# Toeplitz tiles half loaded and half copied on chip, single reversed tiles, stores in quarters

## The chip, the cores and the metric

The kernel runs on one core of one Trainium2 chip, as one launch. The metric is device time in microseconds, as the median of several executions. The core has a matrix engine (TensorE, PE in the rows), VectorE (DVE), ScalarE (ACT), GpSimd (POOL), a sync engine (SyncE, SP) that mostly issues DMAs, and 16 DMA engines. SBUF is the memory on the chip, 128 rows (partitions) of bytes; PSUM is the memory into which TensorE writes.

## The reference

An audio tower of five parts, one after another. Only the first two matter here:

```python
h = _L0_tok_ref(x, ...)                     # windows of 5 frames, linear, relu, batch norm: (64, 252, 128)
h = h + _L0_attn_ref(_layernorm(h), W_proj, W_filt)
h = h + _L0_ffn_ref(_layernorm(h), ...)     # mixture of experts, experts choose tokens
h = h + _L1_attn_ref(_layernorm(h), ...)    # retention
h = h + _L1_ffn_ref(_layernorm(h), ...)     # mixture of experts, one expert per token

def _L0_attn_ref(X, W_proj, W_filt):
    x = einsum('btw,wvs->btvs', X, W_proj)          # 4 projections per token
    f = einsum('tw,wvs->tvs', positions, W_filt)    # 3 filters as long as the sequence
    y = x[..., 0]
    for i in range(3):
        y = causal_convolution(y, f[..., i]) * x[..., i + 1]   # per channel, along the 252 tokens
    return y
```

Here B = 64 sequences, L = 252 tokens, F = 128 channels, all float32. The reference convolves by Fourier transforms; the kernel does it as matrix products with Toeplitz matrices.

## The kernel before, in words

The stages run one after another, each a block in which the five engines run their own instruction lists and meet at semaphores. `tdnn` computes the tokens and writes the filters, padded with zeros, to DRAM (`filt_dram`). `first_norm` normalises, keeps the residual in DRAM (`h0_dram`) and leaves the features in SBUF as `fm`, 128 channels by 64 x 252 tokens. `convolutions`, the stage that the change is about, writes its result to `att_dram`, which `attach_and_choose` reads.

`convolutions` makes two passes (`PASSES`, the loop over `g`) of 64 channels each (`WIDE`). A pass has two parts.

Projections (L449 to L459): 64 banks of PSUM, each of 4 matmuls (`QT`) over tiles of 126 tokens (`HALF`). TensorE takes a tile of `fm` as it is for the first 32 banks and with its tokens reversed for the other 32, since the convolution's direction alternates from stage to stage. GpSimd makes the reversed tiles, two at a time, in a ring of three pairs `rev` (L498 to L506). ScalarE copies each finished bank to `x` in SBUF (L484 to L492).

Convolutions (L461 to L478): 48 steps (`STEPS`), 16 for each of the 3 filters, 4 channels (`QC`) per step. For each channel TensorE multiplies the signals with two 126 x 126 blocks of the channel's Toeplitz matrix. Row p of that matrix is the padded filter shifted by p elements, so the tile `toep` is loaded from DRAM with a source pattern that advances one element per partition (L440), 126 rows of 252 elements for each of two channels; two such tiles per step, `TILES` = 96 per pass, in a ring of `TR` = 6. SyncE issues the load of tile m when the matmuls of tile m - 6 are done (`conv_done`, L441 and L442). VectorE multiplies each step's result with the next projection (L529), or, in the last 16 steps, writes the pass's output into `x` (L535).

Stores: GpSimd waits for 40 of the 48 products and stores the first 32 channels (L508 to L510, `STORES` = 2, `CG` = 32), then for all and stores the rest, and then tells ScalarE (`att_stored`) that this part of `x` may be written by the next pass, which ScalarE waits for at the 33rd bank (L488). SyncE loads `w_proj` (128 KB) at the start of each pass (L433), behind the last loads of `toep` of the pass before. The matmuls are in float32; the trace shows two records, a weight load and a matmul each, for every matmul of the code.

## Time and profile before

| | us |
|---|---|
| median of 3 executions | 1779.67 (1779.06 to 1786.36) |
| the profiled execution | 1787.49 |
| its span in the trace | 1785.8 |
| PE, DVE, ACT, POOL busy | 1554.3, 909.9, 766.4, 720.6 |
| `convolutions` in the span | from 143 to 483 |

The rows below are from this one profiled execution. Starts are microseconds from the start of the span. In the order of time, a row gives start, length, engine, line, operation, what it writes and reads, and how many alike follow each other; in square brackets stands the idle time ahead of it and what ended it. SPq and POOLq are the queues in which an engine issues DMAs. A matmul's record is longer than the distance to the next, since matmuls overlap.

### The profile page before, as it was taken

The numbers are of one execution on the slowest core, as the hardware profiler recorded it, in microseconds if no ns is written. First come the engines' busy times: TensorE is split into PE (matmuls) and PEld (weight loads), VectorE is DVE, ScalarE is ACT, GpSimd is POOL, SyncE is SP. The second block draws the span as 40 slices with busy tenths as digits, with TensorE's granted clock in tenths as the row PEclk, the third lists the DMA queues.
The fourth block names the chain that finished last, engine by engine and source line by source line (L and its number), as shares of the span: only waits on it lengthen the run. The fifth ranks groups of instructions, "written<-read, shape, count | busy, mean of one in ns | idle before, by whom it ended". The sixth has DMA issues, their size and how long they took to land. (4 is left out here: it accounts for less than half of the span.)

```text
span 1785.8 us, 43098 instructions
## 1 busy us (share of the span) xinstructions
PE 1554.3 (87%) x13365; PEld 1244.8 (70%) x13366; DVE 909.9 (51%) x2816; ACT 766.4 (43%) x1490; POOL 720.6 (40%) x1082
## 2 busy tenths in 40 slices
PE   8678998999647649999999969999999982999999
PEld 5468988998646627887778745556555551999998
DVE  3781134023358853555555547777777773333333
ACT  7665400620055423333333226667666751444443
POOL 0351500230044367766666521655555565111111
PEclk9757999999865569999999989999999995999999
DMA  6331298259786621111111020111111112333333
GB/s 163 110 104 50 76 238 250 85 136 238 234 240 194 184 75 52 53 46 47 46 45 46 9 113 25 38 38 45 41 41 35 46 39 73 98 103 102 101 103 95
DMA packets 178262, 171.98 MB, mean 96 GB/s; under 512 B 34522, under 2 KB 164300, under 8 KB 176616
## 3 DMA queue, kind: packets, MB, share of 16 engines
q1 hardware_dynamic: 162584, 136.96, 26.9%
q0 software_dynamic: 15552, 33.33, 6.2%
q8 instruction: 81, 1.33, 0.3%
q14 instruction: 45, 0.37, 0.1%
HBM read 117.28 MB, written 52.93 MB: 95 GB/s over the span
## 5 line engine op out<-in xcount | busy, mean ns | idle before, releaser
L895 POOL DMA_INDIRECT xs_f<-xn_dram,rows x240 | 228.3, 951 | 113.7 <-issue 67.5
L1821 ACT ACTIVATE hid_i<-p_ui,b1e 128x256 f32<-128x256 f32 x280 | 117.6, 471 | 177.2 <-PE p_ui L1774 175.5
L1559 DVE TENSOR_TENSOR probs_g<-p_sc,decay 126x1008 f32<-126x1008 f32 x128 | 153.7, 1201 | 63.3 <-PE p_sc L1326 62.2
L476 PE MATMUL p_c<-x_buf,toep 126*126 126x128 f32 x768 | 159.6, 290 | 21.9 <-DMA toep<-filt_dram 19.3
L1515 POOL DMA_INDIRECT xs_dram<-xs,idx x128 | 128.9, 1007 | 84.6 <-DVE idx L1627 45.0
L529 DVE TENSOR_TENSOR x_buf<-p_c,x_buf 126x512 f32<-126x512 f32 x64 | 44.3, 692 | 214.8 <-PE p_c L477 214.8
L477 PE MATMUL p_c<-x_buf,toep 126*126 126x128 f32 x768 | 149.9, 277 | 0.0
L492 ACT ACTIVATE x_buf<-p_p 126x512 f32<-126x512 f32 x128 | 79.0, 617 | 153.1 <-PE p_p L455 153.1
L1020 ACT ACTIVATE hid<-p,b 128x512 f32<-128x512 f32 x128 | 88.0, 687 | 127.3 <-PE p L951 126.3
L476 PEld LDWEIGHTS p_c<-x_buf,toep 126*126 126x126 f32 x768 | 117.3, 193 | 32.2 <-issue 22.2
L1785 PE MATMUL p_yi<-w,hid_i 128*128 x1120 | 138.3, 277 | 0.5
L1774 PE MATMUL p_ui<-xt_i,w1e 128*128 128x256 f32 x560 | 134.4, 383 | 1.6 <-issue 1.6
L1785 PEld LDWEIGHTS p_yi<-w,hid_i 128*128 128x128 f32 x1120 | 130.5, 192 | 3.9 <-issue 3.1
L707 ACT ACTIVATE xn_d<-h,lbi_d,lrs_d 126x128 f32<-126x128 f32 x128 | 52.7, 482 | 175.7 <-POOL lbi_d L736 175.7
L962 PEld LDWEIGHTS p<-w,hid 128*64 128x64 f32 x2048 | 111.1, 137 | 23.6 <-ACT hid L1020 17.4
L975 PE MATMUL p_of<-y_f,back 128*126 128x128 f32 x1024 | 120.4, 276 | 6.0 <-DVE h L1062 3.3
L951 PE MATMUL p<-xg,w 128*128 128x512 f32 x256 | 118.3, 606 | 5.4 <-ACT xg L1010 3.8
L975 PEld LDWEIGHTS p_of<-y_f,back 128*126 128x126 f32 x1024 | 116.7, 191 | 7.7 <-issue 4.7
L962 PE MATMUL p<-w,hid 128*64 128x128 f32 x2048 | 118.9, 274 | 0.0
L477 PEld LDWEIGHTS p_c<-x_buf,toep 126*126 126x126 f32 x768 | 117.7, 193 | 0.0
L1774 PEld LDWEIGHTS p_ui<-xt_i,w1e 128*128 128x128 f32 x560 | 102.1, 192 | 13.5 <-issue 1.3
L1751 POOL COPY b1e<-b 128x4 f32 x70 | 13.0, 186 | 217.3 <-ACT hid_i L1821 210.8
(233 smaller groups left out, 3048.9 us busy)
## 6 DMA issues: line engine op xcount, KB each, us to landing
toep<-filt_dram SPq DMA_DIRECT2D x192, 248.1 KB
xs_i<-xs_dram SPq DMA_DIRECT2D x70, 128.0 KB, 2.0
h_i<-h_dram SPq DMA_DIRECT2D x70, 128.0 KB, 2.0
out<-res SPq DMA_DIRECT2D x70, 128.0 KB, 1.7
h_dram<-ht SPq DMA_DIRECT2D x32, 252.0 KB
att_dram<-x_buf POOLq DMA_DIRECT2D x4, 2016.0 KB, 11.3
h<-h_dram SPq DMA_DIRECT2D x16, 504.0 KB
att<-att_dram SPq DMA_DIRECT2D x64, 126.0 KB
```

The costliest lines, as they stand in the source:

```text
L476: pe.matmul(to, near, x[:, o, :, p, ch * B:(ch + 1) * B], start=True, stop=False)
L477: m = pe.matmul(to, far, x_blocks[:, 0:y0 + 1:y0, :], start=False, stop=True)
L895: pool.indirect_dma_start(xs[:, c % 2, b, :], None, xn_dram[:, :], bass.IndirectOffsetOnAxis(ap=rows[:, p, b * EP + c:b * EP + c + 1], axi ...
L951: pe.matmul(p_1[(c * 4 + j) % 3][:, 0:G * SLOTS], w1[:, 2 * c + e, f * F:(f + 1) * F], xg[:, c % 2, :, e * SLOTS:(e + 1) * SLOTS], start=T ...
L962: m = pe.matmul(p_2[half][e * SLOTS:(e + 1) * SLOTS, b * F:(b + 1) * F], hid[:, c % 2, e, f, half * G // 2 + b, :], w2[:, 2 * c + e, f, :] ...
L975: m = pe.matmul(p_o[0:HALF, (b * 2 + half) * F:(b * 2 + half + 1) * F], back[:, c % 2, b, e, half * HALF:(half + 1) * HALF], y[:, p, e, 2 ...
L1020: act.activation(hid[:, c % 2, e, f, :, :], p_1[(c * 4 + j) % 3][:, 0:G * SLOTS].rearrange("f (b s) -> f b s", b=G), ACT.Gelu, bias=b1[:, ...
L1515: pool.indirect_dma_start(xs_dram[:, :], bass.IndirectOffsetOnAxis(ap=idx[:, w, j:j + 1], axis=0), xs[:, w, j * F:(j + 1) * F], None).then ...
L1559: dve.tensor_tensor(probs[:, n % 2, :, :].rearrange("t (r p) x -> t r (p x)", p=2), p_s[0:HALF, :, 0:2 * HALF], decay[:, :, :].rearrange(" ...
L1774: m = pe.matmul(p_u[u][c // 2][:, c % 2 * RB:(c % 2 + 1) * RB], w1e[:, u, c * F:(c + 1) * F], xt[:, u, :], start=True, stop=True)
L1785: m = pe.matmul(p_y[u][:, r * F:(r + 1) * F], hid[:, u, c, r * 128:(r + 1) * 128], w2[:, bass.ds(e * (CH * F) + c * F, F)], start=(c == 0) ...
L1821: m = act.activation(hid[:, u, c, :], p_u[u][c // 2][:, c % 2 * RB:(c % 2 + 1) * RB], ACT.Relu, bias=b1e[:, u, c:c + 1])
```

## The change

It touches `convolutions` and what is allocated and loaded around it.

Toeplitz tiles: one slot of the ring `toep` now belongs to a step, that is to four channels, and there are `TR` = 3 slots. Two loads fill it. The low one writes partitions 0 to 63 for the step's first two channels, rows of 252 + 64 = 316 elements; the high one writes partitions 64 to 127 for the other two, to another place in the row. Since row p + 64 is row p shifted by 64 elements, the missing rows are in the loaded ones: ScalarE copies 64 rows up for the first two channels (`raised`), GpSimd copies 64 rows down for the other two (`lowered`). TensorE waits for these copies instead of the loads. SyncE issues the low load when the first half of the step three before is done, and the high one when its second half is.

Reversed features: `rev` is four single tiles, one for each matmul of a bank. VectorE fills tiles 0 and 2 (`reverse`), GpSimd 1 and 3. Tile j is filled for bank q when matmul j of bank q - 1 is done (`rev_used`; for the last tile `proj_done`).

Stores: each of the two stores of a pass is made as four. Those of pass 0 are issued by GpSimd after the third bank of pass 1. In pass 1 the first is issued behind GpSimd's copy of step 42 and 40 products, the second at the end.

`w_proj` is loaded for pass 0 during `first_norm` and for pass 1 in the middle of pass 0. The loop over the passes is unrolled on SyncE and GpSimd. `ident` is no longer held in SBUF through `convolutions` and is loaded again at the start of `attach_and_choose`.

```diff
@@ first_norm
+        w_in = k.sem("w_in_b")
...
         def _(sp):
+            sp.dma_start(w_proj[:, :, :], d["w_proj"][:, 0, :, :]).then_inc(w_in, 16)
             with sp.Fori(0, NQ // U) as i:
...
+            sp.wait_ge(w_in, 16)
@@ convolutions
     ctx = ExitStack()
     with ctx:
-        RR = 3
-        w_proj = k.sb(ctx, "w_proj", [F, 2, 2 * WIDE])
+        TR = 3
+        SHIFT = 64
+        FROM = (0, L + SHIFT)
         x_buf = k.sb(ctx, "x_buf", [HALF, B + 8 * WIDE * B])
         x = x_buf[:, B:].rearrange("t (o h p n) -> t o h p n", o=2, h=2, p=2)
         x_blocks = x_buf[:, :].rearrange("t (k b) -> t k b", b=B)
-        toep = k.sb(ctx, "toep", [HALF, TR, 2, L])
-        rev = k.sb(ctx, "rev", [F, RR, 2, HALF])
+        toep = k.sb(ctx, "toep", [128, TR, 2, 2 * L + SHIFT])
+        rev = k.sb(ctx, "rev", [F, QT, HALF])
         p_p = [k.ps(ctx, f"p_p{r}") for r in range(4)]
         p_c = [k.ps(ctx, f"p_c{r}") for r in range(4)]
         BANKS = 2 * NQ
         NW = WIDE // QC
         STEPS = STAGES * NW
-        TILES = 2 * STEPS
         STORES = WIDE // CG
+        CHUNKS = 4
+        PIECE = CG * B // CHUNKS
         w_in = k.sem("w_in")
-        toep_in = [k.sem(f"toep_in{r}") for r in range(TR)]
+        low_in = [k.sem(f"low_in{r}") for r in range(TR)]
+        high_in = [k.sem(f"high_in{r}") for r in range(TR)]
+        raised = k.sem("raised")
+        lowered = k.sem("lowered")
         zeros_set = k.sem("zeros_set")
-        rev_ready = k.sem("rev_ready")
-        first_used = k.sem("first_used")
+        rev_ready = [k.sem(f"rev_ready{v}") for v in range(2)]
+        rev_used = k.sem("rev_used")
         proj_done = k.sem("proj_done")
         proj_copied = k.sem("proj_copied")
         conv_done = k.sem("conv_done")
@@ -426,20 +436,38 @@
             return s % 2, s // 2
+        def reverse(eng, g, q, j):
+            if q == 0:
+                eng.wait_ge(proj_done, g * BANKS + NQ // 2)
+            elif j == QT - 1:
+                eng.wait_ge(proj_done, g * BANKS + NQ + q)
+            else:
+                eng.wait_ge(rev_used, g * ((QT - 1) * NQ) + (QT - 1) * (q - 1) + j + 1)
+            apart(eng)
+            at = (q * QT + j) * HALF
+            eng.tensor_copy(rev[:, j, :], fm[:, at:at + HALF][:, ::-1]).then_inc(rev_ready[j % 2], 1)
         @block.sync
         def _(sp):
-            with sp.Fori(0, PASSES) as g:
-                sp.wait_ge(proj_copied, g * BANKS + 4)
-                sp.dma_start(w_proj[:, :, :], d["w_proj"][:, bass.ds(g, 1), :, :].rearrange("f g o n -> f (g o) n")).then_inc(w_in, 16)
-                for m in range(TILES):
-                    s, c = m // (2 * NW), (m % (2 * NW)) * 2
+            for g in range(PASSES):
+                for m in range(STEPS):
+                    s, c = m // NW, (m % NW) * QC
                     kind, first = ((0, 1), (1, 0), (0, 1))[s]
-                    at = filt_dram.ap().rearrange("r s c t -> (r s c t)")[
-                        bass.ds(g * (WIDE * PAD) + ((kind * STAGES + s) * F + c) * PAD + first, 1)]
-                    src = bass.AP(at.tensor, at.offset, [[1, HALF], [PAD, 2], [1, L]])
-                    sp.wait_ge(conv_done, g * TILES + m + 1)
-                    sp.dma_start(toep[:, m % TR, :, :], src).then_inc(toep_in[m % TR], 16)
+                    if g + 1 < PASSES and m == STEPS // 2:
+                        sp.wait_ge(proj_copied, (g + 1) * BANKS + 4)
+                        sp.dma_start(w_proj[:, :, :], d["w_proj"][:, g + 1, :, :]).then_inc(w_in, 16)
+                    def rows(c):
+                        at = filt_dram.ap().rearrange("r s c t -> (r s c t)")[
+                            bass.ds(g * (WIDE * PAD) + ((kind * STAGES + s) * F + c) * PAD + first, 1)]
+                        return bass.AP(at.tensor, at.offset, [[1, SHIFT], [PAD, 2], [1, L + SHIFT]])
+                    since(sp, conv_done, 2 * (g * STEPS + m - TR) + 1)
+                    sp.dma_start(toep[0:SHIFT, m % TR, :, 0:L + SHIFT], rows(c)).then_inc(low_in[m % TR], 16)
+                    since(sp, conv_done, 2 * (g * STEPS + m - TR) + 2)
+                    sp.dma_start(toep[SHIFT:128, m % TR, :, L:2 * L + SHIFT], rows(c + 2)).then_inc(high_in[m % TR], 16)
+            sp.wait_ge(w_in, 16 * PASSES)
         @block.tensor
         def _(pe):
@@ -449,13 +477,13 @@
                 for n, (o, q) in enumerate(banks()):
                     pe.wait_ge(proj_copied, g * BANKS + n + 1)
                     for j in range(QT):
-                        if o == 0 and j % 2 == 0:
-                            pe.wait_ge(rev_ready, g * (2 * NQ) + 2 * q + j // 2 + 1)
-                        tile = fm[:, (q * QT + j) * HALF:(q * QT + j + 1) * HALF] if o else rev[:, (2 * q + j // 2) % RR, j % 2, :]
+                        if o == 0:
+                            pe.wait_ge(rev_ready[j % 2], g * (2 * NQ) + 2 * q + j // 2 + 1)
+                        tile = fm[:, (q * QT + j) * HALF:(q * QT + j + 1) * HALF] if o else rev[:, j, :]
                         m = pe.matmul(p_p[n % 4][0:HALF, j * 2 * WIDE:(j + 1) * 2 * WIDE], tile,
                                       w_proj[:, o, :], start=True, stop=True)
-                        if o == 0 and j == 1:
-                            m.then_inc(first_used, 1)
+                        if o == 0 and j < QT - 1:
+                            m.then_inc(rev_used, 1)
                     m.then_inc(proj_done, 1)
                 pe.wait_ge(proj_copied, g * BANKS + BANKS + 4)
                 for n in range(STEPS):
@@ -464,11 +492,10 @@
                     pe.wait_ge(prod_done, g * STEPS + n + 1)
                     for t in range(2):
-                        r = 2 * n + t
-                        pe.wait_ge(toep_in[r % TR], g * (16 * TILES // TR) + 16 * (r // TR) + 16)
+                        pe.wait_ge((raised, lowered)[t], g * STEPS + n + 1)
                         for c in range(2):
                             ch = q * QC + 2 * t + c
-                            tt = toep[:, r % TR, c, :]
+                            tt = toep[0:HALF, n % TR, c, FROM[t]:FROM[t] + L]
                             near, far = (tt[:, HALF:L], tt[:, 0:HALF]) if s % 2 else (tt[:, 0:HALF], tt[:, HALF:L])
                             to = p_c[n % 4][0:HALF, (2 * t + c) * 2 * B:(2 * t + c + 1) * 2 * B]
@@ -490,38 +517,59 @@
                     dst = x[:, o, :, :, :].rearrange("t h p (c b) -> t h (p c) b", b=B)[:, :, :, 2 * q:2 * q + 2]
                     src = p_p[n % 4][0:HALF, :].rearrange("t (b h k) -> t h k b", b=2, h=2)
                     act.activation(dst, src, ACT.Copy).then_inc(proj_copied, 1)
+                for m in range(STEPS):
+                    act.wait_ge(low_in[m % TR], g * (16 * STEPS // TR) + 16 * (m // TR) + 16)
+                    act.activation(toep[SHIFT:128, m % TR, :, 0:L], toep[0:SHIFT, m % TR, :, SHIFT:SHIFT + L], ACT.Copy).then_inc(raised, 1)
         @block.gpsimd
         def _(pool):
             pool.sem_inc(att_stored, 1)
-            with pool.Fori(0, PASSES) as g:
-                for r in range(2 * NQ):
-                    if r < RR:
-                        pool.wait_ge(proj_done, g * BANKS + NQ // 2)
-                    elif (r - RR) % 2:
-                        pool.wait_ge(proj_done, g * BANKS + NQ + (r - RR) // 2 + 1)
-                    else:
-                        pool.wait_ge(first_used, g * NQ + (r - RR) // 2 + 1)
+            def store(g, v):
+                for c in range(CHUNKS):
+                    to = att_dram[bass.ds(g * STORES + v, 1), :, :, c * PIECE:(c + 1) * PIECE].rearrange("o t h n -> (o t) h n")
+                    pool.dma_start(to, x[:, 0, :, 0, v * CG * B + c * PIECE:v * CG * B + (c + 1) * PIECE]).then_inc(att_out[v], 16)
+            for g in range(PASSES):
+                if g > 0:
+                    pool.wait_ge(prod_done, g * STEPS + 4)
+                    pool.wait_ge(proj_done, g * BANKS + 3)
+                    for v in range(STORES):
+                        store(g - 1, v)
+                    for v in range(STORES):
+                        pool.wait_ge(att_out[v], 16 * CHUNKS * g)
+                        pool.sem_inc(att_stored, 1)
+                if g > 0:
+                    pool.wait_ge(lowered, g * STEPS)
+                for q in range(NQ):
+                    for j in (1, 3):
+                        reverse(pool, g, q, j)
+                pool.wait_ge(rev_ready[1], (g + 1) * (2 * NQ))
+                for m in range(STEPS):
+                    pool.wait_ge(high_in[m % TR], g * (16 * STEPS // TR) + 16 * (m // TR) + 16)
                     apart(pool)
-                    pool.tensor_copy(rev[:, r % RR, :, :], fm[:, r * 2 * HALF:(r + 1) * 2 * HALF].rearrange("f (j t) -> f j t", j=2)[:, :, ::-1]).then_inc(rev_ready, 1)
-                for v in range(STORES):
-                    pool.wait_ge(prod_done, g * STEPS + STEPS - (STORES - 1 - v) * (CG // QC) + 4)
-                    pool.dma_start(att_dram[bass.ds(g * STORES + v, 1), :, :, :].rearrange("o t h n -> (o t) h n"),
-                                   x[:, 0, :, 0, v * CG * B:(v + 1) * CG * B]).then_inc(att_out[v], 16)
-                for v in range(STORES):
-                    pool.wait_ge(att_out[v], g * 16 + 16)
-                    pool.sem_inc(att_stored, 1)
+                    pool.tensor_copy(toep[0:SHIFT, m % TR, :, FROM[1]:FROM[1] + L], toep[SHIFT:128, m % TR, :, L:2 * L]).then_inc(lowered, 1)
+                    if g == PASSES - 1 and m == STEPS - CG // QC + TR - 1:
+                        pool.wait_ge(prod_done, g * STEPS + STEPS - CG // QC + 4)
+                        store(g, 0)
+            pool.wait_ge(prod_done, PASSES * STEPS + 4)
+            store(PASSES - 1, STORES - 1)
+            for v in range(STORES):
+                pool.wait_ge(att_out[v], 16 * CHUNKS * PASSES)
         @block.vector
         def _(dve):
-            dve.sem_inc(conv_done, TR)
             dve.sem_inc(prod_done, 4)
+            dve.sem_inc(w_in, 16)
             with dve.Fori(0, PASSES) as g:
+                for q in range(NQ):
+                    for j in (0, 2):
+                        reverse(dve, g, q, j)
                 for n in range(STEPS):
                     s, q = n // NW, n % NW
                     o, p = place(s + 1)
-                    dve.wait_ge(conv_done, g * TILES + 2 * n + 2 + TR)
+                    dve.wait_ge(conv_done, g * (2 * STEPS) + 2 * n + 2)
                     nxt = x[:, o, :, p, q * QC * B:(q + 1) * QC * B]
                     y = p_c[n % 4][0:HALF, :].rearrange("t (c h b) -> t h c b", c=QC, h=2)
                     if s < STAGES - 1:
@@ attach_and_choose
         def _(sp):
+            sp.dma_start(ident[:, :], d["ident"]).then_inc(consts, 16)
             sp.dma_start(wg0[:, :], d["wg0"]).then_inc(consts, 16)
...
-            pe.wait_ge(consts, 16)
+            pe.wait_ge(consts, 32)
@@ audio_tower
-        ident = k.sb(top, "ident", [128, 128])
         small = k.sb(top, "small", [128, 9])
         bn = k.sb(top, "bn", [128, 2])
         front = ExitStack()
         with front:
             fm = k.sb(front, "fm", [F, TOK])
-            tdnn(nc, k, d, ident, small, bn, fm, filt_dram)
-            first_norm(nc, k, d, ident, bn, fm, h0_dram)
-            convolutions(nc, k, d, fm, filt_dram, att_dram)
+            w_proj = k.sb(front, "w_proj", [F, 2, 2 * WIDE])
+            early = ExitStack()
+            with early:
+                ident = k.sb(early, "ident_e", [128, 128])
+                tdnn(nc, k, d, ident, small, bn, fm, filt_dram)
+                first_norm(nc, k, d, ident, bn, fm, w_proj, h0_dram)
+            convolutions(nc, k, d, fm, w_proj, filt_dram, att_dram)
         k.clear_sems()
+        ident = k.sb(top, "ident", [128, 128])
         h = k.sb(top, "h", [HALF, NT * F])
         norm_h = (k.sb(top, "lmv_h", [HALF, NT, 2]), k.sb(top, "lrs_h", [HALF, NT]), k.sb(top, "lbi_h", [HALF, NT]))
         kept = (k.sb(top, "wq", [F, F]), k.sb(top, "wk", [F, F]), k.sb(top, "wv", [F, F]), k.sb(top, "wg_r", [F, F]),
```

## Rows read from the trace of the kernel before

**Rows 1.** Stretches of 20 us: busy us (instructions) of each engine, clock, DMA

```profile
core 0: us, PE busy (x) PEld busy (x) DVE busy (x) ACT busy (x) POOL busy (x), PEclk, DMA share, GB/s
240.00:260.00 20.00, 19.37 (x149) 17.81 (x150) 6.18 (x10) 0.00 (x0) 0.00 (x0) 1.00 0.96 238
340.00:360.00 20.00, 20.00 (x182) 20.00 (x182) 0.00 (x0) 13.81 (x23) 12.39 (x32) 1.00 0.01 2
```

**Rows 2.** TensorE's waits, 143 to 483: us in total, times, longest

```profile
PE p_c L476 <- DMA toep<-filt_dram: 19.3, 18, 5.2
```

**Rows 3.** Order of time, start of the convolutions of pass 0

```profile
206.01 0.60 ACT L492 ACTIVATE x_buf<-p_p 126x512 f32<-126x512 f32 x1 [0.26 <-PE p_p L455]
206.88 0.48 PE L476 MATMUL p_c<-x_buf,toep 126*126 126x128 f32 x2 [0.90 <-ACT x_buf L492]
...
208.19 7.55 SPq L442 DMA_DIRECT2D toep<-filt_dram  x9
```

**Rows 4.** Order of time, end of pass 0 and start of pass 1

```profile
291.68 0.95 POOL L509 DMA_DIRECT2D att_dram<-x_buf  x1 [86.49 <-DVE x_buf L535]
...
303.52 0.76 PE L476 MATMUL p_c<-x_buf,toep 126*126 126x128 f32 x2 [5.24 <-DMA toep<-filt_dram]
304.07 0.64 PE L477 MATMUL p_c<-x_buf,toep 126*126 126x128 f32 x2
304.50 0.63 PE L476 MATMUL p_c<-x_buf,toep 126*126 126x128 f32 x2
...
308.77 0.42 PE L476 MATMUL p_c<-x_buf,toep 126*126 126x128 f32 x2
...
311.36 0.37 SPq L433 DMA_DIRECT2D w_proj<-in_w_proj  x1
...
315.41 4.77 PE L455 MATMUL p_p<-w_proj,fm 128*126 128x128 f32 x26 [2.04 <-DMA w_proj<-in_w_proj]
```

**Rows 5.** Order of time, convolutions of pass 1

```profile
375.06 0.48 PE L476 MATMUL p_c<-x_buf,toep 126*126 126x128 f32 x2 [0.90 <-ACT x_buf L492]
...
459.55 0.72 POOL L509 DMA_DIRECT2D att_dram<-x_buf  x1 [86.18 <-DVE x_buf L535]
...
471.15 0.76 PE L476 MATMUL p_c<-x_buf,toep 126*126 126x128 f32 x2 [5.03 <-DMA toep<-filt_dram]
...
480.43 0.38 PE L477 MATMUL p_c<-x_buf,toep 126*126 126x128 f32 x2
```

**Rows 6.** DMA view of 230 to 280 us: packets, and the loads issued

```profile
DMA packets 12660, 12.16 MB, mean 243 GB/s; under 512 B 668, under 2 KB 12654, under 8 KB 12654
...
toep<-filt_dram SPq DMA_DIRECT2D x48, 248.1 KB
```

**Rows 7.** Order of time, start of the stage `convolutions`

```profile
143.30 0.38 SPq L433 DMA_DIRECT2D w_proj<-in_w_proj  x1
...
145.64 6.54 PE L455 MATMUL p_p<-w_proj,fm 128*126 128x128 f32 x30 [3.62 <-DMA w_proj<-in_w_proj]
```

**Rows 8.** DMA view of 621 to 627 us, 40 slices, and what was issued

```profile
GB/s 0 0 133 225 225 232 246 222 191 218 203 175 134 27 7 7 101 77 146 207 191 236 283 280 283 171 79 24 7 0 0 0 0 300 137 0 0 0 0 0
...
b<-in_b SPq DMA_DIRECT2D x2, 128.0 KB
```

**Rows 9.** DMA issues of the page: count, KB each, median us to landing

```profile
xs_i<-xs_dram SPq DMA_DIRECT2D x70, 128.0 KB, 2.0
...
att_dram<-x_buf POOLq DMA_DIRECT2D x4, 2016.0 KB, 11.3
```

**Rows 10.** Order of time, TensorE begins on reversed tiles, GpSimd refills the first

```profile
176.88 0.49 PE L455 MATMUL p_p<-w_proj,rev 128*126 128x128 f32 x3
...
177.61 0.40 POOL L506 COPY rev<-fm 128x252 f32<-128x252 f32 x1 [13.43 <-PE p_p L455]
```

**Rows 11.** ScalarE by line and shape: busy us, mean ns

```profile
L328 ACT ACTIVATE hn<-fm,bn 128x504 f32 x28 | 22.3, 797 | 0.0
```

**Rows 12.** GpSimd by line and shape: busy us, mean ns

```profile
L506 POOL COPY rev<-fm 128x252 f32<-128x252 f32 x128 | 50.4, 397 | 72.6 <-PE p_p L455 66.7
L1752 POOL COPY w1e<-w 128x512 f32 x70 | 42.6, 609 | 0.0
```

**Rows 13.** VectorE by line and shape: busy us, mean ns

```profile
L1045 DVE TENSOR_SCALAR back<-token,slot_token,slot_gate 128x252 f32<-128x252 f32 x256 | 85.8, 408 | 1.1
```

5 lines of the change are left out of this document (2 added, 3 removed).

## The prediction

> **What bounds the kernel now.** I read the stretches of 20 us first, then the wait groups, then the order of time at the seams of the stage. The change touches one stage, the convolutions, 143 to 483 us of the span; what follows only starts when it is over. In its projections TensorE is the bound: 182 matmul records in 20 us, 0.110 us each, with the DMA engines idle [rows 1]. A bank of four matmuls is 8 records, 0.88 us; a step of the convolution (four channels) is 16 records, 1.76 us if TensorE sets the pace. It doesn't: in the convolution only 149 records fit into 20 us while the DMA engines are 96% busy at 238 GB/s [rows 1]. The wait group shows little of this (19.3 us behind loads of toep) [rows 2], since the lost time is mostly small gaps that count as busy. So I take it from the seams. Pass 0 convolves from 206.88 [rows 3] to 315.41 [rows 4]: 108.5 us. Pass 1 from 375.06 to 480.81, where the last record ends [rows 5]: 105.7 us. The store on GpSimd that waits for product 40 begins 84.8 and 84.5 us in [rows 4, 5]: 2.1 us per step. Two loads are 508 kB a step, and 12.16 MB took 50 us [rows 6], so 508 / 243 = 2.09 us: the DMA engines set the pace. The last 8 steps of pass 0 then take some 22.5 us, not 17: the store of 2 MB shares the engines, TensorE waits 5.24 us, comes back at half clock (records 0.21 apart until 308.8), and w_proj adds 2.04 us at the end [rows 4]. Pass 1 shows the same two waits, 5.03 us at 471.15 and, ahead of pass 0, 3.62 us for w_proj [rows 5, 7].
>
> **Part 1, loads halved.** A step now loads 2 x 64 rows x 2 channels x 1264 B = 324 kB instead of 508. At 243 GB/s that is 1.33 us, under 1.76: TensorE should set the pace. One load in the trace writes 64 rows as well (b2 of the mixture, L658, 512 B pieces, two loads): there bins of 0.15 us reach 283 GB/s [rows 8], so half the rows doesn't mean half the rate. The Trainium skill, "SBUF — State Buffer", sections on the port swizzle and "Can I just issue two DMAs to hit both halves?", says the opposite: rows 0 to 63 reach 8 of 16 ports, 196 GB/s at 1 MiB against 328 for all rows, and two transfers into the two halves gain 6%. By the 196 GB/s of the Trainium skill the step would load in 1.65 us, still under 1.76 but with a tenth of the cover; what it changes is the chance of rival C. The row is above its figure, so the trace does not agree.
>
> **Part 2, the ring with a copy in it.** A half is free when its half step ends, and is needed 2.5 steps = 4.40 us later. Its load is issued 1.31 us after the step's first matmul, so 0.43 after its half step [rows 3]. 128 KB land 2.0 us from issue [rows 9]; 158 KB take some 0.2 more. The copy waits 0.13 (as GpSimd does behind a matmul, 177.48 to 177.61 [rows 10]) and takes: ScalarE at most 0.80 us (504 elements, SBUF to SBUF, with scale and bias [rows 11]); GpSimd 0.60 (252 elements 0.397, 512 0.609 [rows 12]: 0.82 ns per element). Then 0.27 us until a matmul starts, as at 206.61 to 206.88 [rows 3]. Sum 0.43 + 2.2 + 0.13 + 0.80 + 0.27 = 3.8 us, 0.6 under 4.40. Both copies fit in a step (0.80 and 0.60 of 1.76). VectorE's products are unchanged and read PSUM. So 48 steps at 1.76 = 84.5 us. Bounds for the pace: 1.76, and 2.0 if the load lands 0.7 us later than taken (3 steps per loop of 5.3 + 0.7).
>
> **Part 3, the seams.** Pass 0: from 108.5 to 84.5 us, -24.0; its store has moved behind the pass, its w_proj load into the middle of it, ahead of toep loads on SP, where 128 KB cost 0.5 us of transfer with 0.4 us per step to spare. Pass 1: from 105.7 to 84.5 plus what its first store costs. That store now is four pieces of 504 KB. 2.06 MB and the six step loads still to come, 1.94 MB, take 16.5 us at 243 GB/s against 14.1 for 8 steps: a stall of 2.4, I take 3 (bounds 0 and the 8.4 us that pass 0 shows over 14.1). While GpSimd builds four stores (4 x 0.72 to 0.95 [rows 4, 5]) its next copy of toep is queued behind them; that copy is needed 2.5 steps, 4.4 us, after the store's product, so hidden, barely. -18.2. Start of pass 1: 315.41 to 375.06 is 59.7 us for 64 banks that need 56.3 + 0.9; the rest is half clock after the wait. TensorE now arrives warm: -2.4. Start of pass 0: w_proj comes during the stage before, TensorE can start right after 143.3 instead of 145.64 [rows 7]: -2.3. Each convolution now begins behind one copy on ScalarE, queued after its last projection copy: 2 x 0.85 = +1.7. At the start of pass 1 GpSimd issues 8 stores and waits for them: 4.13 MB and three slots (0.97 MB) at 243 GB/s are 21 us, from 3 us in; ScalarE needs them at bank 32, 28 us in, and the reversals begin there too. Nothing, with 4 us of cover. The last store (11.3 us to landing [rows 9]) still stands ahead of the next stage; in pieces I take no change (bounds -1 to +3). ident, 64 KB ahead of the next stage's loads: +0.3.
>
> **Part 4, reversed features.** Before, three double tiles let GpSimd run ahead. Now each of the four tiles is single: read by matmul j of a bank, refilled, read by matmul j of the next, 0.88 us later. The loop on GpSimd: records at 0 and 0.11, end at 0.38; +0.13 to the copy; copy of 126 elements 0.29 (by 0.82 ns from [rows 12]); then 0.05 to 0.27 to the matmul, whose weights also take their 0.10 ahead of it. That is 0.95 to 1.07 us against 0.88. VectorE's is alike: 252 elements take 0.408 us [rows 13], so 126 take some 0.28. I take 0.96: 64 banks x 0.08 = +5.1 (bounds 0 and 16).
>
> **Sum.** -24.0 - 18.2 - 2.4 - 2.3 + 1.7 + 0.3 + 5.1 = -39.8 us. From the profiled execution's 1787.5 (span 1785.8 and 1.7 around it) that is 1747.7; the median of the three runs is 7.8 lower, 1779.7, and the same saving gives 1740.
>
> **Rivals.** A, the ring paces: pace 1.95 for landing later under load (w_proj took 2.0 us longer than its own transfer behind a queue of loads: 311.36 to 315.41 [rows 4]). 96 x 0.19 = +18: 1758. Against it: the queue is now a third empty. B, the reversals pace: if VectorE and GpSimd can't copy at once, a bank needs four copies one after another, 2 x 0.28 + 2 x 0.29 = 1.14 us and more; 64 x 0.26 = 16.6 in place of 5.1: 1752. For it: nothing in the trace shows these two copying side by side. The Trainium skill, "SBUF — State Buffer", section "Who interferes with whom", says that a VectorE copy within SBUF in its two-port mode and any GpSimd operation exclude each other; the mode would also halve VectorE's time per element, which the 0.408 us for 252 elements of a one-input operation [rows 13] don't show. C, slower than before: loads of 64 rows run at half of this kernel's 243 GB/s, as they would if half the rows were half the lanes. A step then loads in 2.66 us, 96 x 0.90 = +86: 1826. It decides from 2.18 us per step (148 GB/s): there the stage costs what it does now. [rows 8] speak against it. The page of the Trainium skill named under part 1 speaks for a part of it. D, better: reversals hidden and no stall at the store, 1732. E, the change doesn't do what it says: the loads are limited by their number, 4 us of loop each, not by bytes; then the pace stays near 2.1, and only the seams are gained: -39.8 + 96 x 0.34 = -7: 1773.
>
> **Chances.** Forecast (within 5 us of 1740) 0.43, D 0.12, B 0.17, A 0.16, E 0.05, C 0.07. The range takes in D with a little of the last store's gain below and A together with part of B above: 1728 to 1768. A measurement of this kernel tells 0.5%, 9 us, from no change: faster 0.87, within 0.05, slower 0.08.
>
> **What would show it.** Right: step pitch on VectorE 1.76 in mid pass; DMA busy about 0.65; no wait of TensorE for w_proj; TensorE's clock full from the first banks of pass 0 until the store of pass 1; TensorE waiting for rev by 0.1 us per bank in the second half of the projections. Wrong: TensorE waiting for the copies of toep (A, C, E, told apart by the pitch and the DMA share), copies on GpSimd or VectorE longer than 0.3 us in the projections (B), a gap at bank 32 of pass 1 (stores late).

## The result, and the profile after

Six runs of each kernel: before 1784.61 us in the median (1779.06 to 1787.17), changed 1772.02 (1769.32 to 1773.49), ratio 0.9931 with a 95% interval of 0.9912 to 0.9949. The change makes the kernel some 0.7% faster, where 2.2% were forecast. The profiled execution took 1769.32 us with a span of 1767.5, 18.2 less than before.

The two traces, cut at the same marks as the forecast. A mark is the first projection, the first convolution matmul or the last record of a pass; "first sum" is VectorE's first sum in the next stage, which was at 498.80 us before and is at 480.54 now.

| stretch, us | before | changed | measured | forecast |
|---|---|---|---|---|
| start of the span to the first projection | 145.64 | 143.43 | -2.2 | -2.3 |
| projections of pass 0, entry copy included | 61.24 | 63.55 | +2.3 | +3.4 |
| convolutions of pass 0, to pass 1's first projection | 108.53 | 93.55 | -15.0 | -24.0 |
| projections of pass 1 | 59.65 | 61.01 | +1.4 | +1.0 |
| convolutions of pass 1 | 105.75 | 96.91 | -8.8 | -18.2 |
| last record to the first sum | 17.99 | 22.09 | +4.1 | +0.3 |
| from there to the end of the span | 1287.0 | 1287.0 | 0 | 0 |
| sum | | | -18.2 | -39.8 |

The two stretches of 20 us of [rows 1], now (same columns):

```profile
240.00:260.00 20.00, 18.02 (x159) 17.50 (x158) 6.91 (x10) 6.31 (x11) 6.06 (x10) 1.00 0.67 169
340.00:360.00 20.00, 20.00 (x167) 19.87 (x165) 9.07 (x40) 12.86 (x21) 12.28 (x42) 1.00 0.00 1
```

The DMA engines are busy 0.67 in place of 0.96, about as forecast, and still TensorE gets 159 records into 20 us and not 182. The projections on reversed tiles, in the second line, lose a little too: 167 in place of 182. TensorE's waits in the stage, 143 to 483 us (total, times, longest), against [rows 2]:

```profile
PE p_c L503 <- POOL toep L551: 7.8, 9, 3.7
PE p_c L503 <- ACT toep L522: 6.0, 5, 1.4
PE p_p L483 <- issue: 2.6, 1, 2.6
PE p_p L483 <- DVE x_buf L562: 1.5, 1, 1.5
```

Both copies of toep are now waited for, which the prediction named as a sign against it. They are not slow themselves. From the groups of lines, and the issues with KB and median us to landing:

```profile
L522 ACT ACTIVATE toep<-toep 64x504 f32<-64x504 f32 x96 | 59.3, 621 | 124.4 <-DMA toep<-filt_dram 124.4
L551 POOL COPY toep<-toep 64x504 f32<-64x504 f32 x96 | 58.6, 617 | 126.3 <-DMA toep<-filt_dram 126.0
...
toep<-filt_dram SPq DMA_DIRECT2D x192, 158.0 KB, 3.3
att_dram<-x_buf POOLq DMA_DIRECT2D x16, 504.0 KB, 8.0
```

Each takes 0.62 us and waits for its load; a load lands 3.3 us from its issue. The order of time around one late load:

```profile
234.48 0.57 SPq L467 DMA_DIRECT2D toep<-filt_dram  x1
236.24 0.57 SPq L467 DMA_DIRECT2D toep<-filt_dram  x1
237.69 0.62 ACT L522 ACTIVATE toep<-toep 64x504 f32<-64x504 f32 x1 [1.09 <-DMA toep<-filt_dram]
241.19 0.62 ACT L522 ACTIVATE toep<-toep 64x504 f32<-64x504 f32 x1 [2.88 <-DMA toep<-filt_dram]
241.96 0.46 PE L503 MATMUL p_c<-x_buf,toep 126*126 126x128 f32 x2 [1.35 <-ACT toep L522]
```

The load issued at 234.48 is copied at 237.69, 3.2 us later; the next one, issued at 236.24, only at 241.19, 4.95 us later, and TensorE stands 1.35 us. VectorE's products show that this is the pattern: of the 47 intervals between the products of pass 0, 36 are 1.75 to 1.80 us, TensorE's own pace; 11 are longer (up to 3.34) and together hold all of the 6.2 us by which the 47 exceed full pace.

The way round the ring can be read one load at a time as well: from the end of the half step that frees a half slot to the end of the copy into it, and the 0.15 us to the matmul. For the 90 half loads of pass 0 behind the first three slots it is 4.2 us in the median, 28 of them are above the 4.40 us that three slots allow, and the longest is 5.7. SP issues each 0.02 us after the half is free (in the median), and a copy starts at most 0.12 us behind its landing.

The end of both passes:

```profile
297.54 0.38 PE L504 MATMUL p_c<-x_buf,toep 126*126 126x128 f32 x2
300.53 1.69 PE L483 MATMUL p_p<-w_proj,fm 128*126 128x128 f32 x13 [2.61 <-issue]
...
440.42 3.02 POOL L531 DMA_DIRECT2D att_dram<-x_buf  x4
441.70 0.57 SPq L469 DMA_DIRECT2D toep<-filt_dram  x1
441.71 1.05 DVE L583 TENSOR_TENSOR x_buf<-p_c,x_buf 126x256 f32<-126x256 f32 x2 [1.04 <-PE p_c L504]
442.80 1.79 POOL L551 COPY toep<-toep 64x504 f32<-64x504 f32 x2
444.11 0.48 PE L503 MATMUL p_c<-x_buf,toep 126*126 126x128 f32 x2 [1.55 <-POOL toep L551]
446.16 3.39 SPq L467 DMA_DIRECT2D toep<-filt_dram  x1
450.93 0.61 POOL L551 COPY toep<-toep 64x504 f32<-64x504 f32 x1 [6.34 <-DMA toep<-filt_dram]
451.59 0.48 PE L503 MATMUL p_c<-x_buf,toep 126*126 126x128 f32 x2 [3.70 <-POOL toep L551]
452.77 1.04 DVE L583 TENSOR_TENSOR x_buf<-p_c,x_buf 126x256 f32<-126x256 f32 x2 [4.68 <-PE p_c L504]
458.49 1.02 DVE L583 TENSOR_TENSOR x_buf<-p_c,x_buf 126x256 f32<-126x256 f32 x2 [0.70 <-PE p_c L504]
459.81 3.02 POOL L531 DMA_DIRECT2D att_dram<-x_buf  x4 [4.33 <-DVE x_buf L583]
472.78 0.37 SPq L678 DMA_DIRECT2D ident<-in_ident  x1
480.54 0.76 DVE L806 TENSOR_TENSOR h<-att,h 126x256 f32<-126x256 f32 x2 [21.03 <-DMA att<-att_dram]
```

Between the passes TensorE no longer waits for w_proj, but stands 2.61 us with nothing to wait for. Around the store at 440.42 the last 7 intervals of pass 1 take 20.7 us (437.80 to 458.49) for 12.3 at full pace. TensorE stands twice in them. The first time, 1.55 us, it waits for a copy whose load had landed at 441.69, while GpSimd was issuing the four stores; the copy starts at 442.80. The second time, 3.70 us, the load itself is late: issued at 441.70, it landed at 450.81, 9.1 us later. Behind that the granted clock is 0.51 from 453.0 to 456.5 us, and one step takes 3.7 us in place of 1.76. The store also held SP, which spent 3.39 us on the issue at 446.16. Behind the last product the next stage begins 14.3 us later (458.49 to 472.78).

### The profile page after: what moved, and what is told of

Same layout as the page of the kernel before. It is cut to its first block and busy times, and to the rows that moved or that the text cites. A ratio compares the mean times of both kernels' runs of the same rounds, so it can differ in the third digit from the quotient of the medians.

```text
span 1767.5 us, 43023 instructions
## 1 busy us (share of the span) xinstructions
PE 1544.6 (87%) x13365; PEld 1240.5 (70%) x13366; DVE 938.9 (53%) x2944; ACT 825.9 (47%) x1586; POOL 776.2 (44%) x1190
## 5 line engine op out<-in xcount | busy, mean ns | idle before, releaser
L503 PE MATMUL p_c<-x_buf,toep 126*126 126x128 f32 x768 | 150.4, 278 | 14.4 <-POOL toep L551 7.8
L504 PE MATMUL p_c<-x_buf,toep 126*126 126x128 f32 x768 | 148.0, 274 | 0.0
L503 PEld LDWEIGHTS p_c<-x_buf,toep 126*126 126x126 f32 x768 | 115.4, 190 | 18.2 <-POOL toep L551 10.4
L522 ACT ACTIVATE toep<-toep 64x504 f32<-64x504 f32 x96 | 59.3, 621 | 124.4 <-DMA toep<-filt_dram 124.4
L504 PEld LDWEIGHTS p_c<-x_buf,toep 126*126 126x126 f32 x768 | 115.8, 190 | 0.0
L551 POOL COPY toep<-toep 64x504 f32<-64x504 f32 x96 | 58.6, 617 | 126.3 <-DMA toep<-filt_dram 126.0
```

The costliest lines, as they stand in the source:

```text
L503: pe.matmul(to, near, x[:, o, :, p, ch * B:(ch + 1) * B], start=True, stop=False)
L504: m = pe.matmul(to, far, x_blocks[:, 0:y0 + 1:y0, :], start=False, stop=True)
```

## The experiments

Edits are to the changed kernel if not said otherwise. For every run the 47 intervals between products in a pass are read off VectorE's rows (82.7 us at full pace). An interval is late above 1.85 us, and the excess is what the late ones have over 1.76 together. A ratio is to the kernel before, run beside it, with its 95% interval.

### Is it the reloading?

e1_no_reload: nothing is loaded into toep after the first three slots; both copies stay, paced by the steps.

```
+ if g or m >= TR: continue            # no reload
- act.wait_ge(low_in[m % TR], ...)     + act.wait_ge(conv_done, ...)
- pool.wait_ge(high_in[m % TR], ...)   + pool.wait_ge(conv_done, ...)
```

> Leaves out every load of toep but those of the first three slots; both copies of each step are still made, now held by the matmuls that free the slot (so most Toeplitz tiles hold old filters). After the change the convolutions took 90.9 us (pass 0) and 96.7 us (pass 1) where 48 steps of TensorE are 84.5. Theory (ring): a half load lands 3.3 us after its issue where I took 2.2, which leaves the loop of three slots no slack, and every late landing goes straight to TensorE. Then without the loads both passes take 84.5 to 85.5 us, no stall near the store, and the kernel takes about 1754 us. Rival (copies): the copies on ScalarE and GpSimd with their semaphores hold TensorE; then the pitch stays near 1.87, pass 0 near 90, and only the stall near the store goes: about 1766 us.

Measured: 1747.14 us, ratio 0.9788 (0.9742 to 0.9834). Both passes ran their 47 intervals in 82.7 us. The stretch 240 to 260 us of this run:

```profile
240.00:260.00 20.00, 20.00 (x184) 20.00 (x184) 7.67 (x12) 7.14 (x12) 6.64 (x11) 1.00 0.01 2
```

With all 192 copies in place TensorE is never late. So the copies alone cost nothing (in the way round, behind a load, their 0.62 us still count), and the whole loss inside the convolutions comes with the loads: 6.2 us in pass 0 and 12.2 in pass 1, store included. The time came out 7 us below the theory's 1754. The two profiled executions differ by 22 us, of which the convolutions hold 19.2; the rest is not explained.

### Partitions, bytes or pieces?

e7_rows64 and e7_rows128: every reload carries 126 KB, once as 64 rows x 2 channels, once as 128 rows x 1 channel. Either leaves part of the tiles unloaded, so both compute something else.

```
rows64:  toep[0:SHIFT, slot, :, 0:L]    from [[1, SHIFT], [PAD, 2], [1, L]]
rows128: toep[:, slot, 0:1, 0:L]        from [[1, 128], [PAD, 1], [1, L]]
```

> Behind the first three slots each half load brings rows of 252 instead of 316 elements, still into 64 partitions, two channels, 128 pieces (so 64 columns of each copy are old). 126 KB instead of 158. It is the control of the next run. Theory (ring): landing is mostly fixed, so 3.3 us falls to 3.1 or 3.2 and the gaps of TensorE shrink by some 2 us per pass: about 1768. If the rate of bytes were what makes it late, landing falls by a fifth, to 2.7, and the time by 8: 1764.

> The same bytes and the same 128 pieces of 252 elements per half load as the run before it, but into all 128 partitions and one channel (so the second channel of each pair and part of the copies is old). Theory that half the partitions are the slow part: the issue on SP takes 0.35 us instead of 0.57, a load lands after some 2.2 us instead of 3.1, and TensorE runs at 1.76 per step: 84.5 to 85.5 us per pass and about 1758 in all. Rival: pieces and bytes alone decide; then landing and time equal those of the run with 64 rows within 0.2 us and 2 us.

Measured: 1766.39 us (0.9911, 0.9879 to 0.9943) and 1766.51 (0.9892, 0.9844 to 0.994). The landing (min/median/max) of each:

```profile
L474 SPq DMA_DIRECT2D toep<-filt_dram x93: 573/574/1921, 206.3 to 439.8; - x93
DMA to landing us min/median/max: 2.8/3.0/8.6
```

```profile
L474 SPq DMA_DIRECT2D toep<-filt_dram x93: 319/320/1362, 207.9 to 445.3; - x93
DMA to landing us min/median/max: 2.8/3.1/8.6
```

All partitions or half of them: 3.0 against 3.1 us, and the same time, as the rival said. A fifth fewer bytes saves 0.2 to 0.3 us of landing. Pass 0's excess is 2.6 and 4.1 us where it was 6.2; but the traces that have three slots and the unchanged loads in pass 0 range from 3.8 to 8.3, so only the 2.6 stands apart. What half the partitions do cost is the issue on SP, 574 ns against 320, for the same bytes; SP has room for two of them in 1.76 us.

### How long is the way round, and is it its middle or its spread?

e10_two_slots: `TR = 3` becomes `TR = 2`. e11_four_slots: in pass 1 a fourth slot, in the space of fm, which nobody reads once the projections are done. e8_deep9: nine such slots. Core of the last two, which also write TensorE's and ScalarE's two passes out:

```
+ deep = fm[:, 0:MORE * 2 * (2 * L + SHIFT)].rearrange("f (r c l) -> f r c l", r=MORE, c=2)
+ if g and m == TR: sp.wait_ge(proj_done, PASSES * BANKS)    # then reuse MORE + TR steps back
- if g == PASSES - 1 and m == STEPS - CG // QC + TR - 1: (wait for the product) store(g, 0)
+ (the same store behind GpSimd's last copy)
```

> The changed kernel with two slots in the Toeplitz ring and not three. With three, a half of a slot has 2.5 steps (4.40 us at 1.76) from its last use to its next; with two it has 1.5, so the way round is 1.5 times the interval between products and can be read off. Theory M, the middle of the way round is itself too long for three slots (over 4.40 us, the landing 3.3 us in place of 2.2): the interval comes out at 2.95 to 3.1 us, 96 steps cost 2.95 - 1.87 = 1.08 us or more each, and the time is 1772 + 104 = 1876 to 1890. Theory S, its middle still fits (4.1 to 4.3 us) and what costs is its spread, a load that lands at 4 to 9 us every few steps: interval 2.7 to 2.9, time 1852 to 1870. The forecast's sum of 3.8 us would give 2.55 and 1838.

> As the run with nine more slots in pass 1, but with one more (four in all, the fourth in the space of fm; first store of pass 1 after the last copy, TensorE and ScalarE written out). A half then has 3.5 steps, 6.16 us, from use to use. Theory, as for the two slots: what the ring lacks is 0.3 to 1 us in most steps, so one slot more is enough for the pace: pass 1's 47 intervals take 83 to 85 us, with one load in a while that is later than 6.16 us, and the time is within 2 us of the nine slots' 1753.0. Rival, the depth works by loading far ahead in the projections' wake, so that one slot gives only part of it: 88 to 92 us, 1759 to 1763.

> The changed kernel with nine more slots of the Toeplitz ring in pass 1, in the space of the features fm, which nobody reads once pass 1's projections are done (twelve slots in all; pass 0 keeps three); the first store of pass 1 is issued by GpSimd after its last copy; TensorE and ScalarE have the two passes written out. Theory P, the way round the ring (landing 3.3 us and what stands behind it) sets the pace and the stalls around the store, and neither the copies nor the bandwidth do: pass 1's 47 intervals between products come down from 94.9 to 82.7 us (1.76 each) as in the run that reloads nothing, with all loads and copies in place; with TensorE's jump gone, 1772.0 - 12.2 - 2.6 = 1757.2. Rival Q, transfers into 64 partitions, or the two copies, cannot sustain one step in 1.76 us: a deep ring only delays it, pass 1 stays at 1.85 per step or more, and the time at 1768 or above.

Two slots: 1840.56 us, ratio 1.0301 (1.0273 to 1.0328). The expectation's formula was wrong: a half is freed 0.88 us into its step, so with slots r and interval p it has r x p - 0.88, not (r - 0.5) x p; the two agree only at full pace. Pass 0's 47 intervals took 122.06 us, 2.60 each, so the way round was 2 x 2.60 - 0.88 = 4.3 us in the mean. By the same formula theory M (4.40 or more) asks for 2.64 or more, theory S (4.1 to 4.3) for 2.49 to 2.59, the forecast's 3.8 for 2.34. It is S at its upper end. Read one load at a time, as above, pass 0's way round is shorter still, 4.0 us in the median and 4.6 at most: a step needs the later of its two halves, which the formula puts down to one. So the middle fits into 4.40. Of the spread this run says nothing, since no load of its pass 0 landed later than 3.7 us; with three slots, where loads follow one another more closely, the latest took 4.9. All three expected times (1838 and more) rested on the wrong formula, and the one nearest to 1840.56 is the forecast's by luck.

Four slots: 1754.34 us (0.9819, 0.9792 to 0.9845); nine more: 1752.98 (0.9821, 0.9795 to 0.9846). In both, pass 1's 47 intervals take 82.72 us: not one is late. TensorE's waits between 355 and 450 us with four slots, and with twelve, are one row each, the entry copy:

```profile
PE p_c L518 <- ACT toep L538: 1.4, 1, 1.4
```

Pass 0 of the same two runs, still on three slots, has 8 and 11 late intervals and 6.9 and 8.3 us of excess. One slot more, worth 1.76 us, is enough; the rival (depth works by loading far ahead) is out. Not all of pass 1's 12.2 us is the slot's, though, since both runs also move the first store behind the last copy. In the first 40 intervals, ahead of that store, the changed kernel exceeds full pace by 3.8 us, and that is the slot's alone; for the last 7 the next section has the store moved without the slot. No run had a fourth slot with the store left where it was.

The twelve-slot run also bears on the rate into 64 partitions. Its stretch while the deep slots fill:

```profile
372.00:382.00 10.00, 10.00 (x94) 10.00 (x93) 3.89 (x6) 3.76 (x7) 4.12 (x7) 1.00 1.09 239
```

These are loads into half the partitions, several under way at once into both halves, at 239 GB/s; before, 126 rows at a time moved at 238 [rows 1]. The pieces are 1264 B here and were 1008 B there, so what is alike is the rate of bytes, not of pieces. The rate of loads into one half alone isn't measured by any run.

### The store inside pass 1, and the quarters

e6_store_late: the first store of pass 1 goes out with the last. e3_whole_stores: `CHUNKS = 4` becomes 1.

> The changed kernel with the first store of pass 1 issued only after the last product, together with the last one. Theory C, the hole behind product 41 (20.7 us for the last 7 intervals, where 12.3 is full pace) is this store: its 2 MB share the DMA engines with the loads, which land at 6 to 10 us, and GpSimd's copy stands behind its issue. Without it the last 7 intervals take 12.3 to 13.5 us (-7.5), but 4 MB move after the last product in place of 2, at the 270 to 280 GB/s of the quarters, +7.3: time 1771 to 1773, unchanged. Rival R, the hole is the ring's (it would come without the store): the 7 intervals keep 16 us or more, and the time is 1779.

> The changed kernel with each store to att_dram again one transfer of 2016 KB, not four of 504 KB; nothing else moves. Theory P, the quarters cost time at the end: GpSimd spends 3.02 us issuing four pieces, of which the first 0.75 is enough, and its copies of Toeplitz tiles stand behind them in pass 1; after the last product the next stage began 14.5 us later where it was 11.5 before the change. By P the end falls back to 11.5 to 12.5 (-2.5) and the hole around 440 us shrinks by 1 to 2: 1772.0 - 3.5 to -4.5 = 1768. Rival Q, the quarters do no harm and the end is longer because two stores of 2016 KB are now under way at once (the first is issued at 440 and not at 460): then the time stays within 1 us of 1772, and the hole around 440 us keeps its 5 to 8 us.

Store late: 1773.93 us (0.9932, 0.991 to 0.9954), unchanged as C said. The last 7 intervals fall from 20.7 to 13.7 us, and from the last product to the first sum it is 29.4 us where it was 22.0: what the hole cost, the end takes back. So 7.0 us of the hole are the store's, and 1.4 come without it. With twelve slots (the store is issued at 431.18, after the last copy) neither is paid: the 7 intervals take 12.3.

Whole stores: 1769.49 us (0.9912, 0.9882 to 0.9942), not told from the changed kernel in the sum. In the trace the end is 18.2 us long and not 22.0, so P is right on that. It is right on the hole too: with GpSimd's issue down to 0.71 us the 7 intervals take 19.0 us, 1.7 less, which is the size of the 1.55 us wait behind the four issues; in the six traces with quarters, three slots and loads of 158 KB they take 20.4 to 21.6. The larger part of the hole stays and is not the issue's. The last store in stretches of 2 us (end of each row: clock, DMA share, GB/s), in quarters and whole:

```profile
462.00:464.00 2.00, 0.00 (x0) 0.00 (x0) 0.00 (x0) 0.00 (x0) 0.83 (x2) 0.82 0.98 283
464.00:466.00 2.00, 0.00 (x0) 0.00 (x0) 0.00 (x0) 0.00 (x0) 0.00 (x0) 0.50 0.97 252
466.00:468.00 2.00, 0.00 (x0) 0.00 (x0) 0.00 (x0) 0.00 (x0) 0.00 (x0) 0.50 0.85 279
468.00:470.00 2.00, 0.00 (x0) 0.00 (x0) 0.00 (x0) 0.00 (x0) 0.00 (x0) 0.50 0.25 94
```

```profile
464.00:466.00 2.00, 0.00 (x0) 0.00 (x0) 0.00 (x0) 0.00 (x0) 0.00 (x0) 0.50 0.92 340
466.00:468.00 2.00, 0.00 (x0) 0.00 (x0) 0.00 (x0) 0.00 (x0) 0.00 (x0) 0.50 0.89 348
468.00:470.00 2.00, 0.00 (x0) 0.00 (x0) 0.00 (x0) 0.00 (x0) 0.00 (x0) 0.50 0.70 287
```

The same 2 MB move at 340 to 348 GB/s whole and at 252 to 283 in quarters. From the first issue to the last landing it is 8.1 us against 10.3, so the store itself holds 2.2 of the 3.8 us; the rest lies behind its landing and is not explained.

### The seams and the reversed tiles

e4_pe_unrolled: TensorE's `with pe.Fori(0, PASSES) as g` becomes `for g in range(PASSES)`. e5_seams: the kernel before, with w_proj loaded in the stage ahead and in the middle of pass 0. e2_rev_once: only the first group's four tiles of a pass are reversed and all banks read them (part of the work is left out).

> The changed kernel with TensorE's loop over the two passes written out twice (the other engines as they are). Theory P: the 2.61 us in which TensorE stood between pass 0's last product matmul and pass 1's first projection, with nothing that it waited for in the trace ([2.61 <-issue]), is the jump back at the end of its loop, which the wait for w_proj hid before the change; without the jump it falls below 0.5 and the time to 1772.0 - 2.3 = 1769.7. Rival Q: it is not the jump but the fetching of code that has not run for 150 us, or a wait that the trace does not show: the gap stays at 2 to 3 us and the time at 1772.

> The kernel before with one part of the change alone: w_proj has its own place, its first half is loaded in the stage ahead and the second in the middle of pass 0; ring, reversal and stores as before. The prediction put 2.3 us on the start of the stage and 2.0 on the start of pass 1. Theory P: both come, 1786.0 - 4.3 = 1781.7. Rival Q: at pass 1 TensorE's jump back takes 2.6 us, so that the wait for w_proj of 2.04 us [rows 4] is only replaced by it: the stage starts 2.2 us earlier and nothing more is won, 1783.8, and the trace shows a gap of 2 to 3 us put down to issue in place of the wait.

> Leaves out the refilling of the reversed tiles: each pass makes only the four of the first bank and all 32 banks use them (so most projections of the second half are of the wrong tokens). Theory: the single tiles cost TensorE 0.09 us per bank (ACT copies 0.97 apart instead of 0.88), so the second half of each projection falls from about 31 to 28.2 us and the kernel by 5.8 us, to about 1766. Rival: the longer pitch has another cause (a semaphore wait ahead of every matmul); then the pitch stays 0.97 and the time 1772.

Their traces are read together, by the two rows that pass 1's projections give in the order of time, on fm (32 banks, 28.2 us at full pace) and on rev. Before the change:

```profile
315.41 30.07 PE L455 MATMUL p_p<-w_proj,fm 128*126 128x128 f32 x256 [2.04 <-DMA w_proj<-in_w_proj]
345.32 28.85 PE L455 MATMUL p_p<-w_proj,rev 128*126 128x128 f32 x256
```

The changed kernel:

```profile
300.53 28.42 PE L483 MATMUL p_p<-w_proj,fm 128*126 128x128 f32 x256 [2.61 <-issue]
328.79 31.32 PE L483 MATMUL p_p<-w_proj,rev 128*126 128x128 f32 x256
```

The seams alone (on the kernel before):

```profile
309.62 31.24 PE L458 MATMUL p_p<-w_proj,fm 128*126 128x128 f32 x256 [3.34 <-issue]
340.70 28.86 PE L458 MATMUL p_p<-w_proj,rev 128*126 128x128 f32 x256
```

Reversals left out:

```profile
296.40 31.09 PE L483 MATMUL p_p<-w_proj,fm 128*126 128x128 f32 x256 [3.79 <-issue]
327.33 28.32 PE L483 MATMUL p_p<-w_proj,rev 128*126 128x128 f32 x256
```

And two more, e13_more_code (below) and e6_store_late:

```profile
298.96 30.07 PE L483 MATMUL p_p<-w_proj,fm 128*126 128x128 f32 x256 [2.55 <-issue]
```

```profile
298.34 28.42 PE L483 MATMUL p_p<-w_proj,fm 128*126 128x128 f32 x256 [2.98 <-issue]
```

Unrolled: 1766.16 us (0.9893, 0.987 to 0.9917), by the medians 5.9 below the changed kernel where P expected 2.3; the two intervals overlap slightly, so the size of the gain is not settled. The gap is gone (the next pass's first projection follows the last matmul without a break), so it belonged to the jump or to what it fetches, not to a hidden wait. Part of the surplus can be the clock: behind the gaps of 3.34 and 3.79 us the projections on fm take 31.1 to 31.2 us and not 28.4. The granted clock of their first 10 us is 0.73 and 0.75 in these two traces, between its levels of 1.2 and 2.4 GHz, where the changed kernel's, behind 2.61 us, is 1.00. The gap alone does not decide it: behind 2.55 us they took 30.1, behind 2.98 only 28.4. Of the twelve traces in which the jump can be seen (gaps of 1.8 to 4.2 us) seven show such a loss. So the jump costs 1.8 us in one execution and up to 6.5 in another.

Seams alone: 1788.86 us (1.0018, 0.9999 to 1.0037), no gain. The wait at the start went, but between the passes the jump's 3.34 us took the place of the 2.04, and with the clock 31.24 us that of 30.07: +2.5 in all, which eats the 2.3 us of the wait at the start. This is rival Q's mechanism at a higher price.

Reversals left out: 1768.41 us (0.9900, 0.9874 to 0.9926). By its time it isn't told from the changed kernel. In the trace a pass of reversed tiles takes 28.32 us where the changed kernel's takes 31.32 (and before 28.85): 3.0 us against nothing, 2.5 against the old way. The semaphore waits are still there, so the rival is out.

### Why does a load land 3.3 us after its issue, and what makes single ones late?

e12_aligned: source rows 64 B apart and aligned to 64 B (they are 4 B apart). e14_own_rows: rows 1280 B apart. e13_more_code: ten empty instructions a step on ScalarE and on VectorE.

```
aligned:  [[16, SHIFT], [368, 2], [1, L + SHIFT]]
own rows: [[320, SHIFT], [64 * 320, 2], [1, L + SHIFT]]
```

> The changed kernel with the Toeplitz loads' source rows 64 B apart and starting at multiples of 64 B, where they are 4 B apart and start anywhere: same pieces (64 rows x 2 channels x 1264 B), same destinations. What is loaded is then no Toeplitz matrix, so this computes something else. Theory G, the pieces' addresses make the landing 3.3 us where the prediction took 2.2: with aligned rows it falls to 2.3 to 2.7, the late intervals between products in pass 0 fall from 11 (6.2 us over full pace) to 0 to 4 (under 2 us), and the time to about 1760. Rival H, the landing goes by the number of pieces and their bytes: it stays at 3.2 to 3.4 and the time at 1772.

> As the run with aligned rows, but the rows are 1280 B apart, so that no two of them read the same bytes of DRAM. This too computes something else. By G with its cause in the overlap of the rows (64 rows of one load read the same 1.5 kB), the landing falls here below that of the aligned rows, by 0.3 us or more; by G with its cause in the alignment both runs are alike at 2.3 to 2.7 us; by H both stay at 3.2 to 3.4, 1772.

> The changed kernel with ten instructions that do nothing in every step of the convolution on ScalarE and ten on VectorE, both of which are under 60% busy there: some 1900 instructions more in the stage. In the changed kernel's pass 0, five of the eight intervals between products that are over 2.0 us have a 16 KB packet of the instruction queue in the 4 us before them. Theory I, these fetches delay the loads that stand behind them on a DMA engine: with more code to fetch there are about twice as many such packets, and the time that pass 0's intervals take over full pace goes from 6.2 to 9 us or more, the whole to 1776 or above. Rival N, the coincidence is none: the excess stays at 5 to 8.3 us as in the other runs with this ring, and the time within 3 us of 1772.

Measured: aligned 1769.18 us (0.9902, 0.9878 to 0.9926), landing 3.2, excess of pass 0 4.1; own rows 1767.21 (0.9895, 0.9871 to 0.9918), landing 3.0 to 3.1, excess 2.5; more code 1772.06 (0.9925, 0.9901 to 0.995), landing 3.3, excess 4.5. So the addresses hold 0.1 to 0.3 us of the landing, far from the 0.6 to 1.0 that G asked for; H is nearer. The third run says little: with the added code, 208 to 298 us shows 7 packets on the main instruction queue against 8 without, so nothing was doubled.

The traces themselves say more about the late loads. The DMA view of 236 to 242 us, around the load that landed 4.93 us after its issue at 236.24, has this row (queue, packets, MB, share):

```profile
q8 instruction: 1, 0.02, 1.0%
```

That packet, 16 KB of instructions, starts at 239.1 us and takes 1.0 us. Of the 90 half loads of pass 0 behind the first three slots, 23 had such a packet under way within 2.9 us of their issue, that is before any of them lands. These landed 3.7 us after their issue in the median, the other 67 after 3.3 and none of them later than 3.9. Of the 11 times that TensorE stood, the six whose load met a packet hold 4.7 of the 6.2 us; over nine traces with three slots in pass 0 it is 39 of 46 us. With two slots, 18 loads met a packet and landed no later than the others (3.15 us in the median both), so a packet alone is not enough. As no run changed the number of packets, this is a coincidence in time in trace after trace, and not yet a cause shown by an experiment.

### The version that the runs point to

e9_deep_whole: e8_deep9 with pass 1's two stores whole.

```
+ chunks = 1 if g == PASSES - 1 else CHUNKS
```

> The kernel with nine more slots in pass 1, whose two stores of pass 1 are again one transfer of 2016 KB each (pass 0's stay in quarters). In the run with whole stores the last of them moved at 340 to 348 GB/s where four quarters moved at 252 to 283, and from the last product to the first sum of the next stage it took 18.2 us and not 22.0. Theory: this adds to the deep ring, 1753.0 - 3.8 = 1749.2, and the stretch after the last product falls from 22.5 to 18.5 us. Rival: with the first store issued only at 431 us its whole 2 MB (done in 7 us) and the last one do not meet, so that quarters cost only their issue here: 1752 or more, the stretch 20 us or longer.

Measured: 1749.74 us against 1786.42 before, ratio 0.9803 (0.9776 to 0.9831): some 2.0% faster than before. From the last product to the first sum it is 18.5 us against 22.5, as expected; the total isn't told from e8_deep9's by these runs.

## Why the prediction was wrong

**What bounded the kernel before: right.** The bytes did: 238 GB/s in pieces of 1008 B, and 239 in pieces of 1264 B with twelve slots. With them down by a third, neither the DMA engines' share (0.67) nor any rate was the limit.

**Part 1: right, on a row that didn't show it.** The 283 GB/s of [rows 8] are the two loads of b2 together, one into each half of the partitions, so they say nothing of one half alone. The runs do: loads into half the partitions, with both halves under way, run at 239 GB/s when they are let, and land as fast as loads of 128 rows of the same bytes. Rival C is out. What the Trainium skill says in "SBUF — State Buffer", section "Can I just issue two DMAs to hit both halves?", 6% from two transfers over one, is no limit here: the step needs 324 kB in 1.76 us, 184 GB/s. With the 196 GB/s that the Trainium skill gives for rows 0 to 63 on the same page, under the port swizzle, 6% more would make 208 (an estimate from that page's figures); the measured 239 decides.

**Part 2, the step that failed.** The sum of the way round was 0.43 + 2.2 + 0.13 + 0.80 + 0.27 = 3.8 us. Measured around the late load shown above: the step before it ends at 233.61 by its product, so the half step at 234.49, and SP issues at 234.48 (0, not 0.43); the load is copied 3.2 to 3.3 us after its issue (not 2.33), the copy takes 0.62 (not 0.80), a matmul follows 0.15 later (not 0.27): 4.0 to 4.1, and 4.2 in the median of all 90. Three terms were too large and one, the landing, taken from a load of other pieces [rows 9], was 0.9 too small. The larger error is of kind, not size: I compared one sum with 4.40, as if every load took the median, and the median still fits. 28 of the 90 ways round don't; 11 of the 47 steps are late, by 0.1 to 1.6 us each, and with three slots nothing catches them. That is -15.0 in place of -24.0 for pass 0, the jump's 2.6 us included, and 3.8 us of pass 1 ahead of its store. The recorded bound of 2.0 us a step is also wrong by its own terms: 3.8 + 0.7 = 4.5 us is 0.1 above 4.40, so a landing 0.7 later gives 1.8 us a step, and 2.0 needs one 1.3 later.

**Part 3, the store: mis-sized.** 3 us were taken for the stall, with an upper bound of 8.4; it is 20.7 - 12.3 = 8.4 us, the bound, of which 7.0 go with the store. I had reckoned by bytes (2.4 us), as if only rates counted; on a ring without slack the delay of single loads does, and one landed 9.1 us after its issue. The issue on GpSimd, "hidden, barely", was not hidden: TensorE stood 1.55 us for the copy behind it, and with 0.71 us in place of 3.02 the 7 intervals took 1.7 us less.

**Part 3, the seams.** The start came as forecast (-2.2); the wait for w_proj there is gone, but one pair of traces can't tell the size, since the first projection lies anywhere from 139.0 to 143.5 us in the traces that have this part of the change. Pass 1's: the wait for w_proj covered a jump of TensorE that no row could show, and removing it won nothing: 2.6 us and more stood behind it. In the profiled execution TensorE did arrive at full clock, +1.4 for pass 1's projections against +1.0 forecast. The eight stores at pass 1 stayed hidden behind the first 32 banks.

**The last store: mis-sized.** I took 0, bounds -1 to +3. In the traces it cost 3.8 (22.0 us against the 18.2 of e3_whole_stores): quarters move at a lower rate than the whole, and the issue of four takes 3.02 us. The times do not tell the two kernels apart.

**Part 4: right.** 31.32 us for 32 banks are 0.98 each against 0.96 taken; +2.5 us a pass, 2.55 forecast. Rival B is out: VectorE's 128 copies took 227 ns in the mean, GpSimd's 294, and in the stretch 340 to 360 us above the two are busy 9.07 and 12.28 us of 20, 21.35 together; their records overlap for 4.0 us of it, so they did run at once. The exclusion that the Trainium skill states in "Who interferes with whom" ("SBUF — State Buffer") does not show as a bound here.

**The rivals.** A was the nearest: loads land later. Its number, 1.95 us a step against (93.55 - 2.61 + 96.91) / 96 = 1.96 over both passes, is partly luck. It has every step slower, where 36 of 47 kept full pace, and the measured mean includes the store's hole, for which the sum already had 3 us. It left out the end and the jump. E's 1773 is close to the time, but by a wrong way: it has 2.1 us a step. The profiled pair misses the forecast by 39.8 - 18.2 = 21.6 us: 9.0 in pass 0 (6.2 late loads, 2.6 the jump), 9.4 in pass 1 (5.4 the store beyond the 3 taken, 3.8 late loads ahead of it), 3.8 at the end, the rest of the seams -0.6. The other 10.4 us between 1740 and 1772.0 are no mechanism: the median of before was 1784.6 in six runs and not 1779.7 as in three, and the profiled executions lie further apart (18.2) than the medians (12.6).

## What to carry to other kernels

A ring is sized by the late transfers, not by the median one: compare the way round of the late ones with the slack. Here a margin of 0.2 us over the median (4.2 in 4.40) lost 6 us in 47 steps, and one slot more lost none; buffers that die in the middle of a stage are the place to look for it. A forecast needs the spread of the landings and not only their median. When a wait is taken away, what stood hidden behind it can be of the same size (here a jump of the loop); by the traces, a transfer that the end waits for should stay whole, while one in the middle belongs where no ring is running on its last slot.

## What the runs showed of the hardware that I had not expected

- A load into 64 partitions occupies SP for 574 ns at issue, one into 128 for 320, at the same bytes (e7_rows64, e7_rows128); the kernel before, with 126 rows, takes 322.
- 158 KB in 128 pieces of 1264 B take 2.9 to 3.0 us to land at best, while a load of 128 KB elsewhere in the kernel takes 2.0 in the median [rows 9]. Addresses explain at most 0.3 of it; the rest stays open.
- Of the loads that met a 16 KB instruction packet within 2.9 us of their issue, the median landed 0.4 us later than that of the others, and nearly all of the latest were among them; with two slots the same packets did nothing.
- A store of 2 MB reaches 340 to 348 GB/s, its four quarters 252 to 283.
- TensorE's jump back over a long loop body stood 1.8 to 4.2 us in twelve traces and was gone without the loop; in seven of them the projections behind it took 1.6 to 2.8 us longer, with a lower granted clock.
- While a store of 2 MB moved, single loads landed 9.5 us after their issue, and one issue on SP took 3.39 us in place of 0.57.
